# Moving the state decay and the key-product scaling of a delta-rule scan to ScalarE in its first 16 chunks

## The chip, the cores and the metric

One core of one Trainium2 chip. The metric is the device time of one launch in microseconds, the median of several runs.

## What is computed

A graph network layer (gather along 41,250 edges, two matrix products, segment sum, a gated update) is followed by a gated delta-rule layer with four experts, of which each token uses two. Only the second layer's recurrence bears on the change:

```python
def step(S, x):
    qt, kt, vt, bt, gt = x
    S = S * jnp.exp(gt)[..., None, None]
    kv = jnp.einsum('bhk,ebhkv->ebhv', kt, S)
    delta = (vt[None] - kv) * bt[..., None]
    S = S + kt[None, :, :, :, None] * delta[..., None, :]
    ot = jnp.einsum('bhk,ebhkv->ebhv', qt * scale, S)
    return (S, ot)
```

There are 8 heads, 4 experts, keys and values of 64 numbers each, and 1,250 tokens, padded to 1,280. All data are fp32.

## The kernel before, in words

The kernel is written engine by engine: each engine's instructions stand in one hand-written order, and semaphores named in the dictionary `S` tie them together. Nothing is scheduled by a tool. The scan over tokens is the last long stage. It works in 40 chunks of 32 tokens (`C`, `NC`), and each chunk in two halves `hh` of four heads. The state is a tile of 128 partitions by 1,024 numbers, `state` (it lies in `accT`), 512 for each half.

A half of chunk c goes through these steps:

1. TensorE multiplies the staged keys and queries by the state (`from_state`, L982). The key product lands in bank 4*hh and raises `ks_mm`, the query product in bank 4*hh+1 and raises `ks_mm` again.
2. VectorE scales the key product by the decay within the chunk (`residual`, L1416, table `Gam`), into the tile `ksd`, and subtracts it from the values (L1419), which raises `r_ok`.
3. TensorE multiplies the result by the inverse of the chunk's triangular system (`solve`, L999), which raises `u_mm`.
4. VectorE scales this (`update`, L1425, `up_ok`). ScalarE copies the unscaled one out for the outputs (`update_back`, L689, `u_ok`).
5. TensorE forms the addition to the state (`add_to_state`, L1013, `su_mm`). GpSimd has in the meantime multiplied the old state by the decay over the whole chunk (`decay_state`, L462, table `GamC`, 128x512 numbers in one instruction, `sd_ok`). VectorE adds the two (`new_state`, L1431, `s_ok`), which opens the next chunk.
6. For the outputs, ScalarE scales the query product (`queries_back`, L680, four instructions of 128x64, one for each expert, `qs_ok`), GpSimd adds the four (`sum_queries`, L474 and L476, `q_sum`), TensorE adds what the chunk itself contributes (`attend`, L1030, `o_mm`), and VectorE adds both (`output`, L1438, `o_ok`). ScalarE also copies the next chunk's keys and queries together once in a chunk (`stage_keys`, L664).

The triangular systems are inverted on VectorE. The first half of the systems is inverted before the scan. The second half is inverted beside it: `inverses` is a generator of 60 instructions, alternately a product (L1360) and an addition (L1363), whose width is 5*j*(31-j) numbers for j from 1 to 30. Seven values of j are done ahead, and in each of the first chunks VectorE takes three more instructions (`next(rest, None)` in `chunk`): one before `update` of half 0, one after `new_state` of half 0, one after `update` of half 1. Those 46 instructions are used up in chunk 15. VectorE's first 20 chunks are written out; the others run in a loop. ScalarE has four chunks written out, GpSimd three, TensorE four.

An instruction that waits holds up everything behind it on its engine. GpSimd, ScalarE and VectorE wait on one another in each half.

Of the kernel before, what the change touches and what calls it, by code (L numbers as in the profile page):

```python
# [9 lines left out]
ALU = mybir.AluOpType  # L10
ACT = mybir.ActivationFunctionType
# [25 lines left out]
NC = 40  # L37
# [5 lines left out]
X = 4  # L43
# [42 lines left out]
def build(nc, io):  # L86
    with ExitStack() as ctx:
# [129 lines left out]
        for name, shape in (("mx", [TT]), ("lg", [TT, X]), ("p", [TT, X]), ("gt", [TT, X, X]), ("eq", [TT, X, X])):  # L217
            n = int(np.prod(shape))
# [5 lines left out]
        for k, name in enumerate(("a", "b", "ax", "eb", "y")):  # L224
# [16 lines left out]
            "sm_mm", "ab_pre", "ab_ok", "gw_ok", "gw_in", "v_st0", "v_st1", "wo_ok",  # L241
            "dec_mm", "dec_ok", "rg_ok", "wd_ok", "kk_mm", "kk_rd", "at1_ok", "d_mm", "e_ok", "eb_ok", "lt_ok", "at_ok", "lt_st0", "lt_st1", "at_st0", "at_st1",
            "l_in0", "l_in1", "x_ok", "x_st", "x_in0", "x_in1", "kv_in0", "kv_in1", "a_in0", "a_in1", "kqs", "q_sum", "wgam_ok", *(f"{x}{hh}" for x in ("ks_mm", "qs_ok", "r_ok", "u_mm", "u_ok", "up_ok", "su_mm", "sd_ok", "s_ok", "o_mm") for hh in range(2)),
            "o_ok0", "o_ok1", "g_st", "g_in", "cn_a", "cn_b", "core_ok", "cT_mm", "cT_ok", "out_mm", "out_ok", "out_st0", "zeros", "x1_st", "x1_in", "inv", "dve2", "bn_std", "bn_pre")}
        landed = [sem(f"landed{k}") for k in range(PGN)]
        block = ctx.enter_context(nc.Block())

# [163 lines left out]
        def _(pool):  # L411
# [47 lines left out]
            def decay_state(c, hh):  # L459
                pool.wait_ge(S[f"s_ok{hh}"], c + 1)  # L460
                pool.sem_inc(S["gather_go"], 1)
                nc.gpsimd.tensor_tensor(sdec4[:, :, hh], state4[:, :, hh],  # L462
                                        GamC[:, :, bass.ds(c, 1), hh * X:(hh + 1) * X].rearrange("p s c n -> p s (c n)")[:, :, :, None]
                                        .to_broadcast([128, 2, X, DK]), ALU.mult).then_inc(S[f"sd_ok{hh}"], 1)

            def sum_queries(c, q, hh):

                if not (isinstance(c, int) and c + hh == 0):
                    pool.wait_ge(S["q_sum"], c * 4 + 2 * hh)
                pool.wait_ge(S[f"qs_ok{hh}"], c + 1)  # L470
                if not (isinstance(c, int) and c < 2):
                    pool.wait_ge(S[f"o_ok{hh}"], c - 1)
                at_ = hh * 256
                nc.gpsimd.tensor_tensor(qtmp, qss[q][:, at_:at_ + 128], qss[q][:, at_ + 128:at_ + 256], ALU.add).then_inc(S["q_sum"], 1)  # L474
                pool.wait_ge(S["q_sum"], c * 4 + (2 * hh + 1))
                nc.gpsimd.tensor_tensor(qsum[q][:, hh * 64:hh * 64 + 64], qtmp[:, 0:64], qtmp[:, 64:128], ALU.add).then_inc(S["q_sum"], 1)  # L476

            decay_state(0, 0)
            sum_queries(0, 0, 0)
            decay_state(0, 1)  # L480
            sum_queries(0, 0, 1)
            decay_state(1, 0)

            def chunk(c, q):
                sum_queries(c, q, 0)
                decay_state(c, 1)
                sum_queries(c, q, 1)
                decay_state(c + 1, 0)

            for c in (1, 2):  # L490
                chunk(c, c % 2)
            with pool.Fori(1, NC // 2 - 1) as i:
                for q in (1, 0):
                    chunk(i * 2 + (2 - q), q)
            for hh in range(2):
# [4 lines left out]
        def _(act):  # L500
# [171 lines left out]
            def queries_back(c, q, hh, n):  # L672
# [8 lines left out]
                                               scale=wGam[:, bass.ds(c, 1), g_:g_ + 1].rearrange("p c n -> p (c n)"))  # L681
                ins.then_inc(S[f"qs_ok{hh}"], 1)

            def update_back(c, q, hh, n):

                act.wait_ge(S[f"up_ok{hh}"], c + 1)
                if n >= 2:
                    act.wait_ge(S[f"o_mm{hh}"], c - 1)
                nc.scalar.activation(usb[q][:, hh * 256:(hh + 1) * 256], psum[:, 4 * hh + 2, 0:256], ACT.Copy).then_inc(S[f"u_ok{hh}"], 1)  # L689

            def chunk(c, q, n, more=True):

                if n >= 1:
                    update_back(c - 1, 1 - q, 1, n - 1)
                queries_back(c, q, 0, n)
                if n >= 1 and more:
                    stage_next(c, q)
                update_back(c, q, 0, n)
                queries_back(c, q, 1, n)

            act.wait_ge(S["wgam_ok"], 1)
            for q in range(2):
                stage_keys(q, q)
            for c in range(4):
                chunk(c, c % 2, c)
            with act.Fori(2, NC // 2 - 1) as i:
                for q in range(2):

                    chunk(i * 2 + q, q, 4)
# [370 lines left out]
        def _(v):  # L1080
# [504 lines left out]
```

## Time and profile before

| | us |
|---|---|
| median of 3 runs | 1297.69 (1297.26 to 1302.33) |
| the profiled execution: its own time | 1302.25 |
| its span, first to last instruction | 1300.4 |
| TensorE busy | 1182.2 |
| VectorE busy | 845.6 |
| ScalarE busy | 487.4 |
| GpSimd busy | 564.6 |

The profiled execution took 4.56 us more than the median, and 1.85 us of its time lie outside its span. The scan begins at 990.6 us of the span and its last state is written at 1246. Busy time is that of compute instructions; a matmul's end is modelled.

### The profile page before, as it was taken

How to read it: one execution, taken by the hardware profiler on the slowest of the kernel's cores; microseconds unless marked ns; L12 is line 12 of the kernel's file. 1: busy time of each engine (PE TensorE's matmuls, PEld its weight loads, DVE VectorE, ACT ScalarE, POOL GpSimd, SP SyncE). 2: the span in 40 equal slices, each digit the busy share in tenths (PEclk: the TensorE clock that was granted, in tenths of full speed). 3: DMA queues.
4: the chain of work that ended last, by engine and by line, in shares of the span. 5: the costliest groups of instructions: out<-in, count | busy, mean ns of one | idle time of the engine just before them, and what ended most of it. 6: DMA issues, size and time to landing. Idle time of an engine off the chain costs nothing.

```text
span 1300.4 us, 25643 instructions
## 1 busy us (share of the span) xinstructions
PE 1182.2 (91%) x8142; PEld 549.5 (42%) x8142; DVE 845.6 (65%) x1522; ACT 487.4 (37%) x1044; POOL 564.6 (43%) x695
## 2 busy tenths in 40 slices
PE   6899999999999979999999999987997666899978
PEld 3333333333333334444444555554443343555544
DVE  4566666666666630354454553699998899878886
ACT  1145554545545521122131334652212223555531
POOL 1277777777777720000000002489003566667720
PEclk9999999999999989999999989989998789999989
DMA  5488888888888851300000064278428422444421
GB/s 204 140 258 259 257 262 254 277 258 256 258 258 256 260 193 77 129 0 1 1 0 1 33 193 97 50 156 197 135 73 215 86 42 50 129 92 79 80 93 65
DMA packets 213493, 186.05 MB, mean 143 GB/s; under 512 B 146111, under 2 KB 171967, under 8 KB 213410
## 3 DMA queue, kind: packets, MB, share of 16 engines
q1 hardware_dynamic: 186050, 97.48, 27.4%
q0 software_dynamic: 25920, 84.96, 21.3%
q10 hardware_dynamic: 1440, 2.62, 0.5%
q8 instruction: 38, 0.62, 0.2%
q14 instruction: 45, 0.37, 0.1%
HBM read 153.12 MB, written 31.89 MB: 142 GB/s over the span
## 4 chain that ended last, share of the span: by engine, by line
PE 53%; DVE 14%; issue 12%; DMA 12%; POOL 5%; ACT 3%; DVEq 1%; POOLq 0%; SPq 0%; ACTq 0%
DMA arena<-P_scratch,arena 10%; PE psum L839 8%; PE psum L844 8%; PE psum L769 6%; PE psum L868 4%; DVE arena L1360 4%; POOL arena L432 3%; PE psum L1013 3%; PE psum L815 3%; PE psum L1074 3%; PE psum L1030 3%; PE psum L744 3%; PE psum L982 3%; DVE xt L1363 2%; PE psum L999 2%
## 5 line engine op out<-in xcount | busy, mean ns | idle before, releaser
L432 POOL DMA_INDIRECT arena<-P_scratch,arena x324 | 310.2, 958 | 109.2 <-issue 91.5
L769 PE MATMUL psum<-arena 128*128 128x512 f32 x648 | 313.8, 620 | 18.4 <-DVE arena L1161 17.2
L1161 DVE TENSOR_TENSOR arena<-psum,arena 128x512 f32<-128x512 f32 x324 | 219.0, 690 | 147.0 <-DMA arena<-P_scratch,arena 125.2
L529 ACT ACTIVATE arena<-arena 128x512 f32<-128x512 f32 x324 | 202.0, 629 | 214.0 <-DVE arena L1161 206.2
L769 PEld LDWEIGHTS psum<-arena 128*128 128x128 f32 x648 | 114.2, 192 | 219.2 <-DVE arena L1161 122.0
L438 POOL MEMSET accT<- 128x5120 f32 x1 | 4.4, 4364 | 321.4 <-DMA arena<-GW_scratch 321.4
L462 POOL TENSOR_TENSOR arena<-accT,arena 128x512 f32<-128x512 f32 x79 | 96.9, 1226 | 95.2 <-DVEq L1401 79.3
L868 PE MATMUL psum<-arena,hT 128*128 128x512 f32 x280 | 125.4, 607 | 2.9 <-ACT arena L653 2.9
L839 PE MATMUL psum<-arena 128*128 128x512 f32 x240 | 108.0, 593 | 0.6 <-ACT arena L548 0.6
L844 PE MATMUL psum<-arena,hT 128*128 128x512 f32 x240 | 107.9, 593 | 0.0
L782 PE MATMUL psum<-arena 128*32 128x512 f32 x648 | 86.3, 605 | 2.4 <-ACT arena L529 2.4
L868 PEld LDWEIGHTS psum<-arena,hT 128*128 128x128 f32 x280 | 54.0, 196 | 69.3 <-issue 65.9
L689 ACT ACTIVATE arena<-psum 128x256 f32<-128x256 f32 x80 | 30.7, 383 | 140.5 <-DVE arena L1425 140.5
L1013 PE MATMUL psum<-arena 32*64 32x256 f32 x632 | 55.8, 420 | 26.8 <-DVE arena L1425 16.2
L999 PE MATMUL psum<-arena,accT 64*64 64x64 f32 x1280 | 57.1, 232 | 22.8 <-issue 21.6
L680 ACT ACTIVATE accT<-psum,arena 128x64 f32<-128x64 f32 x320 | 74.0, 315 | 4.7 <-PE psum L982 3.3
L844 PEld LDWEIGHTS psum<-arena,hT 128*128 128x128 f32 x240 | 45.7, 190 | 57.3 <-issue 57.3
L839 PEld LDWEIGHTS psum<-arena 128*128 128x128 f32 x240 | 45.0, 190 | 54.3 <-issue 53.0
L474 POOL TENSOR_TENSOR arena<-accT 128x128 f32<-128x128 f32 x80 | 38.5, 481 | 66.9 <-ACT accT L680 44.0
L1215 DVE TENSOR_TENSOR arena<-psum,accT 128x1024 f32<-128x1024 f32 x10 | 12.2, 1225 | 78.6 <-PE psum L844 78.6
L999 PEld LDWEIGHTS psum<-arena,accT 64*64 64x64 f32 x1280 | 49.1, 145 | 26.5 <-issue 26.3
L1030 PEld LDWEIGHTS psum<-arena,accT 64*64 64x64 f32 x1280 | 45.9, 140 | 33.5 <-issue 33.5
(206 smaller groups left out, 1567.3 us busy)
## 6 DMA issues: line engine op xcount, KB each, us to landing
arena<-ea_T SPq DMA_DIRECT2D x27, 768.0 KB, 6.0
arena<-P_scratch,arena POOLq DMA_INDIRECT x324, 3.9
X_scratch<-xt SPq DMA_DIRECT2D x2, 2560.0 KB, 9.3
KV_scratch<-arena SPq DMA_DIRECT2D x20, 256.0 KB, 3.0
L_scratch<-arena SPq DMA_DIRECT2D x20, 256.0 KB, 3.7
A_scratch<-arena SPq DMA_DIRECT2D x20, 256.0 KB, 4.5
arena<-KV_scratch SPq DMA_DIRECT2D x80, 64.0 KB, 2.0
accT<-X_scratch SPq DMA_DIRECT2D x80, 64.0 KB, 2.2
```

The source lines that it names most:

```text
L432: nc.gpsimd.indirect_dma_start(pg[:, k % PGN, :], None, P_dram, bass.IndirectOffsetOnAxis(ap=srci[:, k:k + 1], axis=0)).then_inc(landed[k ...
L462: nc.gpsimd.tensor_tensor(sdec4[:, :, hh], state4[:, :, hh], GamC[:, :, bass.ds(c, 1), hh * X:(hh + 1) * X].rearrange("p s c n -> p s (c n ...
L529: nc.scalar.activation(rl[:, k % RLN, :], pg[:, k % PGN, :], ACT.Relu).then_inc(S["relu_ok"], 1)
L769: nc.tensor.matmul(psum[:, k % RB, :], ea[:, k // LAST % 2, (k % LAST) * TP:(k % LAST + 1) * TP], a["w1e"], start=True, stop=True).then_in ...
L782: nc.tensor.matmul(psum[W * j:W * j + W, 4, :], oh[:, b % 2, k - b * BODY, :], rl[:, k % RLN, :], start=(u % GT == 0), stop=(u == last), s ...
L839: m = nc.tensor.matmul(psum[0:TP, q + g_, :], aggT[:, k, rows_], wih[:, k, g_ * D:(g_ + 1) * D], start=(k == 0), stop=(g_ == 2 and k == KC ...
L844: m = nc.tensor.matmul(psum[0:TP, q + g_ + (g_ == 2), :], hT[:, k, rows_], whh[:, k, g_ * D:(g_ + 1) * D], start=(g_ == 2 and k == 0), sto ...
L868: m = nc.tensor.matmul(psum[:, VRING[n % 4] if n >= 0 else proj_bank(m_), :], hT[:, k, t * 128:(t + 1) * 128], proj[w][:, k, :], start=(k ...
L999: m = nc.tensor.matmul(psum[rows_, 4 * hh + 2, e * 64:(e + 1) * 64], xbd[r // 2][rows_, r % 2, g_, :], resid[rows_, g_ * 64:(g_ + 1) * 64] ...
L1013: m = nc.tensor.matmul(psum[64 * h2:64 * h2 + 64, 4 * hh + s_, 256:512], kvg[r // 2][rows_, r % 2, hh * 64:hh * 64 + 64], ups[rows_, hh * ...
L1030: m = nc.tensor.matmul(psum[rows_, 4 * hh + 3, 0:64], abd[r // 2][rows_, r % 2, g_, :], usb[r % 2][rows_, g_ * 64:(g_ + 1) * 64], start=(e ...
L1161: nc.vector.tensor_tensor(pg[:, slot, :], psum[:, k % RB, :], pg[:, slot, :], ALU.add)\
```

## The change

ScalarE gets two functions. `keys_scaled` takes over the scaling of the key product (L1416) as four instructions of 128x64 with a per-partition scale, for both halves of each of the chunks 0 to 15. `decay_state` takes over the decay of the state (L462) as eight instructions of 128x64 with a per-partition scale, in the same chunks. GpSimd keeps only the query sums there, and VectorE begins each half with the subtraction and waits for ScalarE's new semaphore `k_sc`. From chunk 16 on everything is as it was. ScalarE's and GpSimd's loops begin at chunk 16 and 17, and the chunks ahead of them are written out.

```diff
+SHARED = 16
@@ GpSimd
-            decay_state(0, 0)
-            sum_queries(0, 0, 0)
-            decay_state(0, 1)
-            sum_queries(0, 0, 1)
-            decay_state(1, 0)
+            for c in range(SHARED):
+                for hh in range(2):
+                    sum_queries(c, c % 2, hh)
+            decay_state(SHARED, 0)
...
-            for c in (1, 2):
-                chunk(c, c % 2)
-            with pool.Fori(1, NC // 2 - 1) as i:
+            chunk(SHARED, SHARED % 2)
+            with pool.Fori(SHARED // 2, NC // 2 - 1) as i:
@@ ScalarE
+            def decay_state(c, hh):
+
+                act.wait_ge(S[f"s_ok{hh}"], c + 1)
+                for s_ in range(2):
+                    for e in range(X):
+                        ins = nc.scalar.activation(sdec4[:, s_, hh, e, :], state4[:, s_, hh, e, :], ACT.Copy, scale=GamC[:, s_, c, hh * X + e:hh * X + e + 1])
+                ins.then_inc(S[f"sd_ok{hh}"], 1)
+
+            def keys_scaled(c, hh):
+
+                act.wait_ge(S[f"ks_mm{hh}"], c * 2 + 1)
+                if c:
+                    act.wait_ge(S[f"r_ok{hh}"], c)
+                for e in range(X):
+                    g_ = hh * X + e
+                    ins = nc.scalar.activation(ksd[:, g_ * 64:(g_ + 1) * 64], psum[:, 4 * hh, e * 64:(e + 1) * 64], ACT.Copy, scale=Gam[:, c, g_:g_ + 1])
+                ins.then_inc(S["k_sc"], 1)
...
-            def chunk(c, q, n, more=True):
+            def chunk(c, q, n, more=True, shared=False):
 
                 if n >= 1:
                     update_back(c - 1, 1 - q, 1, n - 1)
+                if shared:
+                    keys_scaled(c, 0)
                 queries_back(c, q, 0, n)
+                if shared:
+                    decay_state(c, 0)
                 if n >= 1 and more:
                     stage_next(c, q)
                 update_back(c, q, 0, n)
+                if shared:
+                    keys_scaled(c, 1)
                 queries_back(c, q, 1, n)
+                if shared:
+                    decay_state(c, 1)
...
-            for c in range(4):
-                chunk(c, c % 2, c)
-            with act.Fori(2, NC // 2 - 1) as i:
+            for c in range(SHARED):
+                chunk(c, c % 2, c, shared=True)
+            with act.Fori(SHARED // 2, NC // 2 - 1) as i:
@@ VectorE, residual
-                v.wait_ge(S[f"ks_mm{hh}"], c * 2 + 1)
-                nc.vector.tensor_tensor(half(ksd, hh), bank(0, hh), per_system(Gam, c, hh), ALU.mult).then_inc(S["dve2"], 1)
-                v.wait_ge(S[f"kv_in{r // 2}"], i * 64 + 64)
-                v.wait_ge(S["dve2"], c * 2 + (base4 + hh + 1))
+                if isinstance(c, int) and c < SHARED:
+                    v.wait_ge(S[f"kv_in{r // 2}"], i * 64 + 64)
+                    v.wait_ge(S["k_sc"], c * 2 + (hh + 1))
+                else:
+                    v.wait_ge(S[f"ks_mm{hh}"], c * 2 + 1)
+                    nc.vector.tensor_tensor(half(ksd, hh), bank(0, hh), per_system(Gam, c, hh), ALU.mult).then_inc(S["dve2"], 1)
...
```

What the change makes of ScalarE's order in one chunk is seen first. Before, chunk 2 reads so (L689 copies the solved update of one half out of PSUM, L680 scales the query product, L664 stages keys):

```order
L689 ACTIVATE arena<-psum 128x256 [waits up_ok1]
L680 ACTIVATE accT<-psum,arena 128x64 [waits ks_mm0,q_sum]
L680 ACTIVATE accT<-psum,arena 128x64 x3
L664 ACTIVATE arena<-arena 128x256 [waits ks_mm1]
L689 ACTIVATE arena<-psum 128x256 [waits o_mm0,up_ok0]
L680 ACTIVATE accT<-psum,arena 128x64 [waits ks_mm1,q_sum]
L680 ACTIVATE accT<-psum,arena 128x64 x3
```

With the change, the same chunk on ScalarE (L706 is the copy that was L689, L698 the new key scaling, L679 the query scaling, L688 the new decay, L663 the staging):

```order
L706 ACTIVATE arena<-psum 128x256 [waits up_ok1]
L698 ACTIVATE arena<-psum,arena 128x64 [waits r_ok0,ks_mm0]
L698 ACTIVATE arena<-psum,arena 128x64 x3
L679 ACTIVATE accT<-psum,arena 128x64 [waits ks_mm0,q_sum]
L679 ACTIVATE accT<-psum,arena 128x64 x3
L688 ACTIVATE arena<-accT,arena 128x64 [waits s_ok0]
L688 ACTIVATE arena<-accT,arena 128x64 x7
L663 ACTIVATE arena<-arena 128x256 [waits ks_mm1]
L706 ACTIVATE arena<-psum 128x256 [waits o_mm0,up_ok0]
L698 ACTIVATE arena<-psum,arena 128x64 [waits r_ok1,ks_mm1]
```

Behind the last row the second half repeats the rows 3 to 7, on its own semaphores. The key scaling of a half stands behind the copy of the other half's update, which waits for VectorE's `up_ok`.

VectorE, one chunk beside the inverses, before (L1425 is `update`, L1416 the key scaling, L1419 the subtraction, L1431 `new_state`, L1438 `output`, L1360 and L1363 inverse steps):

```order
L1425 TENSOR_TENSOR arena<-psum,arena 128x256 [waits u_mm1]
L1360 TENSOR_TENSOR arena<-ht 128x1170
L1416 TENSOR_TENSOR arena<-psum,arena 128x256 [waits ks_mm0,inv]
L1419 TENSOR_TENSOR arena<-arena 128x256 [waits dve2,kv_in1]
L1431 TENSOR_TENSOR accT<-arena,psum 128x2x256 [waits sd_ok1,su_mm1]
L1438 TENSOR_TENSOR xt<-psum,arena 128x64 [waits q_sum,o_mm0]
L1363 TENSOR_TENSOR ht<-ht,arena 128x5x18x13
L1425 TENSOR_TENSOR arena<-psum,arena 128x256 [waits u_mm0,inv]
L1416 TENSOR_TENSOR arena<-psum,arena 128x256 [waits ks_mm1]
L1419 TENSOR_TENSOR arena<-arena 128x256 [waits dve2,kv_in1]
L1431 TENSOR_TENSOR accT<-arena,psum 128x2x256 [waits sd_ok0,su_mm0]
```

And the same place with the change (L1454 is `update`, L1448 the subtraction, L1460 `new_state`, L1467 `output`, L1385 and L1388 the inverse steps):

```order
L1454 TENSOR_TENSOR arena<-psum,arena 128x256 [waits u_mm1]
L1385 TENSOR_TENSOR arena<-ht 128x1170
L1448 TENSOR_TENSOR arena<-arena 128x256 [waits k_sc,kv_in1,inv]
L1460 TENSOR_TENSOR accT<-arena,psum 128x2x256 [waits sd_ok1,su_mm1]
L1467 TENSOR_TENSOR xt<-psum,arena 128x64 [waits q_sum,o_mm0]
L1388 TENSOR_TENSOR ht<-ht,arena 128x5x18x13
L1454 TENSOR_TENSOR arena<-psum,arena 128x256 [waits u_mm0,inv]
L1448 TENSOR_TENSOR arena<-arena 128x256 [waits k_sc,kv_in1]
L1460 TENSOR_TENSOR accT<-arena,psum 128x2x256 [waits sd_ok0,su_mm0]
```

The two L1416 are gone. Each subtraction now waits for `k_sc` of ScalarE. Before one of them an inverse step stands between it and the `update` ahead of it; before the other nothing does.

## Rows read from the trace of the kernel before

**Rows 1.** Page, part 2: engines' busy share in 40 equal slices of the span, in tenths.
```profile
PE   6899999999999979999999999987997666899978
...
DVE  4566666666666630354454553699998899878886
ACT  1145554545545521122131334652212223555531
POOL 1277777777777720000000002489003566667720
```

**Rows 2.** Windows of the scan: stretch, length, then busy us (count) of each engine.
```profile
core 0: us, PE busy (x) PEld busy (x) DVE busy (x) ACT busy (x) POOL busy (x), PEclk, DMA share, GB/s
996.20:1025.03 28.83, 18.37 (x322) 10.75 (x324) 24.32 (x39) 8.24 (x34) 17.31 (x19) 0.80 0.81 144
1025.03:1078.87 53.84, 36.27 (x676) 22.03 (x678) 50.09 (x79) 16.55 (x66) 34.22 (x36) 0.85 0.25 45
1078.87:1102.94 24.07, 16.04 (x340) 9.86 (x341) 22.33 (x40) 8.33 (x34) 15.07 (x18) 0.93 0.29 55
1102.94:1123.22 20.28, 14.79 (x340) 9.02 (x341) 18.89 (x39) 8.47 (x35) 12.26 (x18) 1.00 0.30 52
1123.22:1128.35 5.13, 5.04 (x126) 3.25 (x128) 4.24 (x11) 3.06 (x13) 3.55 (x6) 1.00 0.41 70
1150.03:1240.73 90.70, 85.68 (x2020) 52.99 (x2020) 75.99 (x182) 51.66 (x199) 63.84 (x108) 1.00 0.49 99
```

**Rows 3.** Groups by line, 996.20 to 1123.22 us: count, busy us, mean ns, idle before.
```profile
L1363 DVE TENSOR_TENSOR ht<-ht,arena 128x920 f32<-128x920 f32 (+14 forms) x23 | 29.8, 1296 | 0.0
L1360 DVE TENSOR_TENSOR arena<-ht 128x990 f32<-128x990 f32 (+14 forms) x22 | 28.8, 1310 | 0.0
L1416 DVE TENSOR_TENSOR arena<-psum,arena 128x256 f32<-128x256 f32 x30 | 12.6, 420 | 1.1 <-PE psum L982 0.5
L689 ACT ACTIVATE arena<-psum 128x256 f32<-128x256 f32 x30 | 11.5, 383 | 84.7 <-DVE arena L1425 84.7
L462 POOL TENSOR_TENSOR arena<-accT,arena 128x512 f32<-128x512 f32 x30 | 45.8, 1528 | 14.7 <-DVE accT L1431 14.3 <-issue 0.2
```

**Rows 4.** Timeline of the scan's chunk 5: start us, length us, instruction.
```profile
1044.07 1.40 DVE L1360 TENSOR_TENSOR arena<-ht 128x1200 f32<-128x1200 f32 x1
...
1044.42 1.95 POOL L462 TENSOR_TENSOR arena<-accT,arena 128x512 f32<-128x512 f32 x1 [0.44 <-DVE accT L1431]
...
1045.65 0.42 DVE L1425 TENSOR_TENSOR arena<-psum,arena 128x256 f32<-128x256 f32 x1
1045.98 1.66 DVE L1363 TENSOR_TENSOR ht<-ht,arena 128x1200 f32<-128x1200 f32 x1
1046.18 0.38 ACT L689 ACTIVATE arena<-psum 128x256 f32<-128x256 f32 x1 [3.18 <-DVE arena L1425]
...
1046.76 0.93 ACT L680 ACTIVATE accT<-psum,arena 128x64 f32<-128x64 f32 x4 [0.19 <-issue]
...
1047.67 0.42 DVE L1416 TENSOR_TENSOR arena<-psum,arena 128x256 f32<-128x256 f32 x1
...
1048.20 0.42 DVE L1419 TENSOR_TENSOR arena<-arena 128x256 f32<-128x256 f32 x1
...
1048.54 0.68 DVE L1431 TENSOR_TENSOR accT<-arena,psum 128x512 f32<-128x512 f32 x1
```

**Rows 5.** ScalarE's timeline just ahead of the scan, and one piece of chunk 4.
```profile
988.65 0.71 ACT L664 ACTIVATE arena<-arena 128x256 f32<-128x256 f32 x2
...
1028.30 0.93 ACT L680 ACTIVATE accT<-psum,arena 128x64 f32<-128x64 f32 x4 [0.18 <-issue]
1029.10 0.43 ACT L664 ACTIVATE arena<-arena 128x256 f32 x1
```

**Rows 6.** Timeline around 1010 us, VectorE in chunk 1 and TensorE behind it.
```profile
1009.56 0.68 DVE L1431 TENSOR_TENSOR accT<-arena,psum 128x512 f32<-128x512 f32 x1
...
1010.15 0.21 DVE L1438 TENSOR_TENSOR xt<-psum,arena 128x64 f32<-128x64 f32 x1
1010.29 1.29 DVE L1360 TENSOR_TENSOR arena<-ht 128x1100 f32<-128x1100 f32 x1
...
1013.01 0.70 PE L999 MATMUL psum<-arena,accT 64*64 64x64 f32 x8 [2.82 <-issue]
```

**Rows 7.** GpSimd's L462 over the whole scan: duration in ns, minimum, median, maximum.
```profile
L462 POOL TENSOR_TENSOR arena<-accT,arena x79: 1034/1042/2080, 990.6 to 1242.2; 128x512 f32<-128x512 f32 x79
```

More of the change, by code:

```diff
@@ L243, in build @@
             "l_in0", "l_in1", "x_ok", "x_st", "x_in0", "x_in1", "kv_in0", "kv_in1", "a_in0", "a_in1", "kqs", "q_sum", "wgam_ok", *(f"{x}{hh}" for x in ("ks_mm", "qs_ok", "r_ok", "u_mm", "u_ok", "up_ok", "su_mm", "sd_ok", "s_ok", "o_mm") for hh in range(2)),
-            "o_ok0", "o_ok1", "g_st", "g_in", "cn_a", "cn_b", "core_ok", "cT_mm", "cT_ok", "out_mm", "out_ok", "out_st0", "zeros", "x1_st", "x1_in", "inv", "dve2", "bn_std", "bn_pre")}
+            "o_ok0", "o_ok1", "g_st", "g_in", "cn_a", "cn_b", "core_ok", "cT_mm", "cT_ok", "out_mm", "out_ok", "out_st0", "zeros", "k_sc", "x1_st", "x1_in", "inv", "dve2", "bn_std", "bn_pre")}
         landed = [sem(f"landed{k}") for k in range(PGN)]
@@ L1413, in residual @@
             def residual(c, r, i, hh):
-                v.wait_ge(S[f"ks_mm{hh}"], c * 2 + 1)
-                nc.vector.tensor_tensor(half(ksd, hh), bank(0, hh), per_system(Gam, c, hh), ALU.mult).then_inc(S["dve2"], 1)
-                v.wait_ge(S[f"kv_in{r // 2}"], i * 64 + 64)
-                v.wait_ge(S["dve2"], c * 2 + (base4 + hh + 1))
+                if isinstance(c, int) and c < SHARED:
[4 more added lines that the diff above has]
+                    nc.vector.tensor_tensor(half(ksd, hh), bank(0, hh), per_system(Gam, c, hh), ALU.mult).then_inc(S["dve2"], 1)
+                    v.wait_ge(S[f"kv_in{r // 2}"], i * 64 + 64)
+                    v.wait_ge(S["dve2"], c * 2 + (base4 - 2 * SHARED + hh + 1))
                 nc.vector.tensor_tensor(half(resid, hh), kvg[r // 2][:, r % 2, 128 + hh * DK:128 + (hh + 1) * DK][:, None, :].to_broadcast([128, X, DK]),
@@ L1467, in _ @@
                     chunk(i, r, False)
-            st.n = base4 + 2 * NC
+            st.n = base4 + 2 * (NC - SHARED)
             v.wait_ge(S["g_in"], 64)
```

## The prediction

> **What bounds the kernel now.** The page's slices [rows 1] show what each stage leans on. The scan fills slices 31 to 38. In its first third (slices 31 to 34) VectorE is at 9 tenths while ScalarE stands at 2 and GpSimd near 3 to 6; later TensorE is at 9. The windows [rows 2] put numbers to it. I cut them at VectorE's L1431 of half 0, one of which closes each chunk's first half, so a window's length is a whole number of chunk periods: chunks 1 to 3 took 28.83 us, 4 to 9 took 53.84 (8.97 each), 10 to 12 took 24.07 (8.02 each), 13 to 15 took 20.28 (6.76 each), chunk 16 took 5.13, and the 18 chunks behind 1150 took 90.70 (5.04 each). The first 15 periods, 127.02 us, are the ones beside the inverses. VectorE was busy for 24.32 + 50.09 + 22.33 + 18.89 = 115.63 us of them, 91%, ScalarE for 41.59. So the early chunks are VectorE's, and taking work from it to the idle ScalarE looks right. The change touches these chunks and, hardly, chunks 0 and 16.
>
> **What leaves VectorE and GpSimd.** VectorE loses two L1416 in a chunk, 420 ns each, 12.6 us for 30 [rows 3]. GpSimd loses L462, 1528 ns in the mean. That mean holds waiting: in rows 4 the L462 that starts 0.35 us into a VectorE inverse step lasts 1.95 us, and a step of 128x1200 that starts while L462 runs lasts 1.66 us, where one that starts free lasts 1.40. The two engines exclude each other here. If every step had paid 0.26 of 1.66 us, that would be 16% of the 58.6 us of steps [rows 3], 9 us at most.
>
> The Trainium skill, SBUF — State Buffer, section "SBUF: two separate sides", says why: VectorE and GpSimd share a port pair as an exclusive lock, taken also by a VectorE instruction with two SBUF inputs. By that rule alone taking L462 from GpSimd gives VectorE back its waits. The trace agrees (1.66 against 1.40). It is priced as a rival below.
>
> **What ScalarE gains.** In one chunk: 8 scalings of the key product and 16 of the state. Four L680, the same form as the new key scaling, take 0.93 us, and the next instruction starts 0.80 us behind their start [rows 5], so 0.20 us each. The decay reads SBUF, which no 128x64 row shows. The two bounds are 0.20 us (L680: same width, a scale for each partition, but from PSUM) and 0.28 us (two L664 in 0.71 us, the second lasting 0.43: SBUF, but 256 wide and without a scale). It shares one trait with each, so I take the middle, 0.24 us; eight are 1.92 us for a half. ScalarE's load in a chunk becomes 2 x (0.38 + 0.80 + 0.80 + 1.92) + 0.43 = **8.23 us**, from 2 x (0.38 + 0.80) + 0.43 = 2.79 now. Even at 0.20 it is 7.59. Chunks 13 to 15 now take 6.76, chunk 15 even less: there ScalarE becomes the bound whatever else happens.
>
> **The handoff.** This is the step that decides the other chunks. VectorE's L1419 now needs ScalarE, and on ScalarE the key scaling stands behind the copy L689, which waits for VectorE's own L1425. From rows 4: L1425 ends at 1046.07, L689 starts 0.11 us later and lasts 0.38, four scalings last 0.93, and a signal back is taken as 0.11 again: **1.53 us** from the end of L1425 to the subtraction. Before the subtraction of half 0 an inverse step stands in that gap. Before the one of half 1 nothing does: now L1416 fills it, 0.33 us start to start and 0.53 more to L1419.
>
> I walk one chunk on VectorE start to start, with a full step (1.40 and 0.04 to the next): L1419 0.34 [rows 4], L1431 0.59 and L1438 0.14 [rows 6], then step and L1425.
> Now: half 0 is 0.34 + 0.59 + 0.14 + 1.44 + 0.33 + 0.53 = 3.37; half 1 has one step more, 0.34 + 0.59 + 1.44 + 0.14 + 0.33 + 1.44 + 0.53 = 4.81; together 8.18.
> With the change: each half is 0.34 + 0.59 + 0.14 + 1.44 + 0.42 (all of L1425) + 1.53 = 4.46, and the third step lies inside the handoff; together 8.92.
> So the walk is 0.74 us longer, although VectorE works 0.84 us less. A handoff costs its whole length where a step covers nothing, and two steps of three stay outside it.
>
> The walk for now falls short of the measured 8.97 by 0.79: port waits, and TensorE at a granted clock of 0.80 to 0.85 [rows 2], part of the time at its lower level of 1.2 GHz. With L462 gone some of this goes, but the query sums L474 and L476 stay on GpSimd, and handoffs pass delays on. I keep 0.5 of it; nothing of it and all of it are the ends of the range.
>
> **The sum**, with steps in proportion to their width (1.40 us at 1200, 1.29 at 1100 [rows 6]):
> - Chunks 1 to 3, steps near 1.25: 8.92 - 2 x 0.15 + 0.5 = 9.1 each, 27.3. TensorE's one pause of 2.82 us in the midst of its L999 [rows 6], with no releaser, stays: 30.1 against 28.8, **+1.3**.
> - Chunks 4 to 9, steps near 1.33: 9.3 each, 55.8 against 53.8, **+2.0**.
> - Chunks 10 to 12, steps near 1.05: the walk gives 8.7, ScalarE's load 8.2, so close that they get in each other's way; 8.8 each, 26.4 against 24.1, **+2.3**.
> - Chunks 13 to 15: steps 0.9 to 0.4, the walk is under 8, ScalarE's load rules; 8.4 each, 25.2 against 20.3, **+4.9**.
> - Chunk 0, where ScalarE's 0.93 us stands before each subtraction in place of 0.42 and the decay comes later: **+1.3**. Chunk 16 starts behind ScalarE's last decay: **+0.5**.
> Together +12.3. Nothing behind chunk 16 changes: same instructions in the same order. TensorE's longer gaps could hold it at 1.2 GHz for a few us more, but in the first 15 chunks it is covered (busy 0.67 of the time). The sum is made against the profiled execution, 1302.25 us, and gives 1314.6 there; that one stood 4.56 above the median 1297.69, so for the median I say **1310.0**.
>
> **Rivals.**
> A. *Faster: ScalarE keeps ahead.* If the key scaling were ready when VectorE comes to it, VectorE would need 115.6 - 12.6 - 9 = 94 us of work and with today's 11.4 idle 105, so ScalarE's load would be the floor: 15 x 7.59 = 114 or 15 x 8.23 = 123 us against 127.0. That is 3.5 to 13 us less, 1284.6 to 1294.2, middle 1289. It is where the port rule leads: the waits given back outweigh the handoff. For it stand VectorE's 91% and ScalarE's 84.7 us of waiting for L1425 [rows 3]. Against it stands that same row: ScalarE always waits for L1425 before L689, and the scaling is behind L689. It decides from the point where VectorE's waits ahead of L1419 are under 0.4 us in a chunk. Chance 0.04.
> The Trainium skill, Perfetto Trace Analysis, section "Optimizing Scalar/DVE Operations", too speaks for it: where VectorE is saturated, moving work to ScalarE may make sense. The rule is about load, and says nothing of a handoff within a chain.
> B. *A wash.* The port relief pays for the handoff in chunks 0 to 12 and only the last three pay: 1297.7 + 4.9 = 1302.6, with a decay at 0.20 us some 2 less, 1300.7. Chance 0.09.
> C. *ScalarE's decay is much dearer.* At 0.28 us the load is 8.87 and the sum grows by some 4, 1314. At the whole 0.43 of an L664 it would be 11.3 in each of 15 chunks, 169.5 against 127.0, 1340. Against it: instructions of one engine overlap in both rows [rows 5]. Chance of over 0.30 us each: 0.04.
> D. *Code.* ScalarE and GpSimd now run 16 chunks of written-out code. If two or three pauses like the one of 2.82 us fall on ScalarE, which has no slack now, the time is 1316 to 1318. Chance 0.08.
> That the change doesn't do what it says I leave out: the order shows both moves.
>
> **The numbers.** The forecast has 0.75, its bounds (0 to 0.79 kept, 0.20 to 0.28 us) reach from 1302 to 1320; with D the range is **1302 to 1321**, which leaves out A, half of B and the dear end of C. A measurement of this kernel tells 0.5%, 6.5 us, from no change: slower by more is 0.75 + 0.08 + 0.04 = 0.87, within is B, 0.09, faster is A, 0.04.
>
> **What would show it.** L1431 to L1431 of one half in chunks 4 to 9 should be 9.1 to 9.5 us, in 13 to 15 about 8.3. VectorE should show an idle time of 1 to 1.5 us ahead of the subtraction of half 1 once a chunk, released by ScalarE's scaling, and ScalarE should be 85 to 95% busy in the last of these chunks. L462's mean should fall to 1.04 us, the median over the whole scan [rows 7]. The decays should stand 0.20 to 0.28 us apart. The prediction is wrong if the subtraction's wait is short, or if the chunks before 10 come out under 8.9 us.

## The result, and the profile after

| | kernel before | with the change |
|---|---|---|
| median of 5 runs, us | 1298.96 (1297.26 to 1302.33) | 1303.96 (1300.82 to 1304.79) |
| ratio | | 1.0034, 95% interval 1.0021 to 1.0048 |
| profiled execution: time, span | 1302.25, 1300.4 | 1300.82, 1298.8 |

By the ratio the change costs 4.4 us (0.34% of 1299; 2.7 to 6.2 by the interval); the two medians differ by 5.0. A second timing, 12 runs of the changed kernel against 31 of the kernel before, gave 1.0021 (1.0005 to 1.0037). The forecast was 12.3 us, a median of 1310.0. The sign held, the size did not: 1303.96 lies at the low end of the range of 1302 to 1321, and 0.34% is less than the 0.5% that I had called no change.

The page of the changed kernel, part 2, answers to [rows 1]. ScalarE has gone from 2 and 3 to 9 tenths in slices 32 to 34, VectorE has fallen from 9 to 7 in slice 34:

```profile
PE   6899999999999979999999999986897676799978
...
DVE  4566666666666630254544563599997887688886
ACT  1154555445555521122231334652215999855531
```

The windows of the changed kernel, cut at the same instruction of the same chunks as [rows 2] (chunks 1 to 3, 4 to 9, 10 to 12, 13 to 15, 16, and the 18 behind 20), with length, then busy us and count of each engine:

```profile
core 0: us, PE busy (x) PEld busy (x) DVE busy (x) ACT busy (x) POOL busy (x), PEclk, DMA share, GB/s
996.43:1022.17 25.74, 18.28 (x336) 10.93 (x336) 20.50 (x33) 24.36 (x106) 10.11 (x12) 0.87 0.89 158
1022.17:1074.87 52.70, 38.17 (x672) 22.05 (x672) 43.60 (x67) 48.74 (x211) 21.33 (x24) 0.81 0.25 47
1074.87:1099.70 24.83, 15.60 (x337) 9.46 (x336) 18.93 (x35) 24.03 (x107) 8.71 (x12) 1.00 0.28 54
1099.70:1123.54 23.84, 15.39 (x336) 9.30 (x336) 14.62 (x35) 23.82 (x108) 5.92 (x12) 1.00 0.25 44
1123.54:1129.08 5.54, 5.13 (x112) 3.10 (x112) 4.69 (x11) 4.97 (x21) 3.60 (x6) 1.00 0.39 74
1149.07:1239.78 90.71, 85.58 (x2020) 52.96 (x2020) 76.10 (x181) 51.88 (x200) 63.86 (x108) 1.00 0.48 98
```

Three things are to be seen. In chunks 13 to 15 ScalarE is busy 23.82 of 23.84 us: it is the bound, 7.95 us a chunk. In chunks 4 to 9 nobody is full (ScalarE 92%, VectorE 83%). And the 18 late chunks take what they took. A reader who sums these rows against [rows 2] finds, though, that the first 15 periods take 127.11 against 127.02: the profiled execution of the changed kernel isn't slower in the scan at all, while the median is. The next section begins with that.

VectorE's groups in 996.43 to 1123.54 us (L1388 and L1385 are the inverse steps, L1448 the subtraction; idle before and its releaser last). They answer to [rows 3]:

```profile
L1388 DVE TENSOR_TENSOR ht<-ht,arena 128x920 f32<-128x920 f32 (+14 forms) x23 | 27.8, 1210 | 0.0
L1385 DVE TENSOR_TENSOR arena<-ht 128x990 f32<-128x990 f32 (+14 forms) x22 | 26.3, 1195 | 0.0
L1448 DVE TENSOR_TENSOR arena<-arena 128x256 f32<-128x256 f32 x31 | 13.2, 426 | 30.3 <-ACT arena L698 29.8
```

VectorE lost 12.6 us of work (the multiplications) and the 45 inverse steps became 4.5 us shorter (54.1 against 58.6), and it now waits 29.8 us for ScalarE. GpSimd's decay, where it is left, no longer meets anything: its longest is now 1.05 us, where [rows 7] has 2.08.

```profile
L463 POOL TENSOR_TENSOR arena<-accT,arena x47: 1036/1042/1047, 1125.0 to 1241.0; 128x512 f32<-128x512 f32 x47
```

One handoff in chunk 5, timeline of VectorE and ScalarE (start us, length us):

```profile
1046.62 0.42 DVE L1454 TENSOR_TENSOR arena<-psum,arena 128x256 f32<-128x256 f32 x1
1047.08 0.38 ACT L706 ACTIVATE arena<-psum 128x256 f32<-128x256 f32 x1
...
1047.36 0.92 ACT L698 ACTIVATE arena<-psum,arena 128x64 f32<-128x64 f32 x4
...
1048.14 0.96 ACT L679 ACTIVATE accT<-psum,arena 128x64 f32<-128x64 f32 x4
1048.38 0.42 DVE L1448 TENSOR_TENSOR arena<-arena 128x256 f32<-128x256 f32 x1 [1.34 <-ACT arena L698]
```

L1454 (`update`) ends at 1047.04, the subtraction starts at 1048.38. The handoff is there, 1.34 us long, not 1.53: L698 starts 0.28 us after L706, not 0.38. ScalarE's next instruction starts before the last has ended.

### The profile page after: what moved, and what is told of

It is laid out like the page before. It is cut to its first block, busy times and chain, and to the rows that moved or that the text cites. A ratio compares the mean times of both kernels' runs of the same rounds, so it can differ in the third digit from the quotient of the medians.

```text
span 1298.8 us, 25667 instructions
## 1 busy us (share of the span) xinstructions
PE 1178.9 (91%) x8142; PEld 545.9 (42%) x8142; DVE 828.4 (64%) x1490; ACT 572.0 (44%) x1428; POOL 531.0 (41%) x663
## 4 chain that ended last, share of the span: by engine, by line
PE 57%; DMA 13%; issue 10%; DVE 9%; ACT 6%; POOL 4%; DVEq 1%; POOLq 0%; SPq 0%; ACTq 0%
DMA arena<-P_scratch,arena 11%; PE psum L893 9%; PE psum L864 8%; PE psum L869 8%; PE psum L794 5%; PE psum L840 3%; PE psum L1038 3%; POOL arena L433 3%; PE psum L1099 3%; PE psum L1055 3%; PE psum L769 3%; PE psum L1007 3%; PE psum L1024 2%; DVE arena L1186 2%; ACT arena L528 2%
## 5 line engine op out<-in xcount | busy, mean ns | idle before, releaser
L794 PE MATMUL psum<-arena 128*128 128x512 f32 x648 | 311.6, 617 | 19.4 <-DVE arena L1186 18.2
L1038 PE MATMUL psum<-arena 32*64 32x256 f32 x632 | 54.8, 412 | 29.8 <-DVE arena L1454 15.2
L679 ACT ACTIVATE accT<-psum,arena 128x64 f32<-128x64 f32 x320 | 76.4, 346 | 0.7
L688 ACT ACTIVATE arena<-accT,arena 128x64 f32<-128x64 f32 x256 | 66.6, 422 | 0.0
L1007 PE MATMUL psum<-accT,arena 64*32 64x256 f32 x1280 | 57.7, 409 | 3.1 <-issue 1.9
L1448 DVE TENSOR_TENSOR arena<-arena 128x256 f32<-128x256 f32 x80 | 37.1, 464 | 34.7 <-ACT arena L698 31.9
L1055 PEld LDWEIGHTS psum<-arena,accT 64*64 64x64 f32 x1280 | 45.5, 139 | 32.5 <-issue 32.5
```

The source lines that it names most:

```text
L794: nc.tensor.matmul(psum[:, k % RB, :], ea[:, k // LAST % 2, (k % LAST) * TP:(k % LAST + 1) * TP], a["w1e"], start=True, stop=True).then_in ...
L1007: m = nc.tensor.matmul(psum[at_:at_ + 32, 4 * hh + w_, 0:256], kqs[q][64 * h2:64 * h2 + 64, 2 * hh + s_, 1 - w_, :], state[64 * h2:64 * h2 ...
L1038: m = nc.tensor.matmul(psum[64 * h2:64 * h2 + 64, 4 * hh + s_, 256:512], kvg[r // 2][rows_, r % 2, hh * 64:hh * 64 + 64], ups[rows_, hh * ...
L1055: m = nc.tensor.matmul(psum[rows_, 4 * hh + 3, 0:64], abd[r // 2][rows_, r % 2, g_, :], usb[r % 2][rows_, g_ * 64:(g_ + 1) * 64], start=(e ...
```

## The experiments

All are timed against the kernel before on the same chip; a gain or loss in us is worked out from the ratio. **Two theories** stood at the start. Theory 1: the key scaling on ScalarE costs through the handoff, the decay on ScalarE gains through the port, and in the late chunks both together overfill ScalarE. Theory 2, the rival: ScalarE's load and its instructions' overhead are the only cost, the handoff is not. For the profiles there was a question ahead of both.

**Which profile to compare with.** The kernel before was run again unchanged, and so was the changed one.

> The kernel before, unchanged, timed against itself and profiled a second time. It tells whether the two pauses in the first profile (2.82 us on TensorE in chunk 2, 1.69 us on VectorE at the entry of its loop, chunk 20) belong to each execution or to some. If to each: chunks 1 to 3 take 28.8 us again, chunk 20 takes 6.7, the time is near 1302. If to some: chunks 1 to 3 about 26.0, chunk 20 about 5.0, the time near 1298. The ratio of the times should be 1.000.

> The changed kernel, unchanged, profiled a second time: the first profile (1300.8 us) is the fastest of its five runs, the others lie 2.4 to 4 us above it. Theory 1 (pauses come and go in both kernels, and the first profile of this one had none): the chunks 0 to 19 as before, and one pause of 2 to 3 us somewhere, time 1303 to 1305. Theory 2 (ScalarE's order costs more in most executions): chunks 13 to 15 above 8.0 us each. Ratio to the kernel before 1.002 to 1.005.

Before: 1300.30 against 1299.13, ratio 1.0001 (0.9985 to 1.0018). Its second profile has a pause of 4.03 us in chunk 2, in TensorE's timeline in the midst of L999 just as in [rows 6], but none at chunk 20:

```profile
1008.90 0.69 PE L999 MATMUL psum<-arena,accT 64*64 64x64 f32 x8 [1.41 <-issue]
1013.62 0.69 PE L999 MATMUL psum<-arena,accT 64*64 64x64 f32 x8 [4.03 <-issue]
```

The changed kernel's second profile has no pause in the scan; its windows are those of the first within 0.3 us, and the execution took 1302.43 us. Of the 1.6 us that it took more, 1.35 lie ahead of chunk 0's state. So neither theory of that text came out as it stood: there was no pause of 2 to 3 us, and chunks 13 to 15 took 7.95 us each, not over 8.0. A third profile of the kernel before followed later:

> A third profile of the kernel before. Two profiled executions had a pause of 2.8 and 4.5 us on TensorE in chunk 2, though the medians of the unprofiled runs fit a scan without it (149.2 us from chunk 0's state to chunk 20's). If the pause is there again, profiled executions of this kernel have it as a rule; without it chunks 1 to 3 take 26 us and the time is near 1298.

(The 4.5 us in this text should be 4.03, as the timeline above shows.) The third has only 0.15 us of idle time at that place, and the execution took 1297.44 us. Its windows, cut as before:

```profile
995.93:1021.74 25.81, 17.49 (x324) 10.22 (x326) 24.15 (x39) 8.10 (x33) 16.61 (x18) 0.87 0.95 170
1021.74:1075.76 54.02, 35.30 (x676) 21.41 (x678) 50.11 (x78) 16.84 (x68) 34.42 (x36) 0.87 0.24 45
1075.76:1099.88 24.12, 17.29 (x340) 10.30 (x341) 22.46 (x40) 8.39 (x34) 15.25 (x18) 0.86 0.29 54
1099.88:1120.56 20.68, 16.14 (x340) 9.56 (x341) 19.00 (x40) 8.60 (x35) 12.33 (x18) 0.92 0.29 51
```

So the pause belongs to some executions. The first profile of the kernel before had caught 2.82 us of it in chunk 2 and 1.69 us of waiting at chunk 20. This third one is the profile to compare with: from chunk 0's state to chunk 20's it takes 150.0 us, the changed kernel 152.6 and 152.9. That is +2.6 to +2.9, and chunk 0 ahead of it adds 1.3 (below): it agrees with both timings. Less their pauses the other two profiles of the kernel before come to 149.3 and 150.2 us. Single stretches scatter more: chunks 4 to 9 took 53.8, 54.7 and 54.0 us in the three, chunks 10 to 12 24.1, 24.7 and 24.1, chunks 13 to 15 20.3, 20.0 and 20.7. What follows from a stretch of one profile holds to about half a microsecond.

**The two halves of the change apart.** Keys only leaves the decay with GpSimd; decay only leaves the key scaling with VectorE.

```diff
 # keys only: ScalarE's chunk, and GpSimd's order as in the kernel before
-                if shared:
-                    decay_state(c, 0)
...
-                if shared:
-                    decay_state(c, 1)
```

> Half of the change: ScalarE scales the key product in chunks 0 to 15, the decay stays with GpSimd everywhere. Theory 1 (the handoff VectorE, ScalarE, VectorE costs, the decay on ScalarE pays): slower than before, and slower than the whole change in chunks 1 to 9 (9.1 to 9.4 us each in place of 8.8), but faster in chunks 13 to 15 (7.0 to 7.7 in place of 7.9), because ScalarE is no longer full; together +4 to +8 us against the kernel before. Theory 2 (the handoff is cheap, ScalarE's load is what costs): faster than before by some 5 us, since VectorE loses 12.6 us of work and ScalarE has room.

```diff
 # decay only: ScalarE's chunk, and residual() as in the kernel before
-                if shared:
-                    keys_scaled(c, 0)
...
-                if shared:
-                    keys_scaled(c, 1)
```

> The other half: ScalarE decays the state in chunks 0 to 15, VectorE scales the key product itself as before. Theory 1: the decay on ScalarE takes GpSimd's long instruction out of VectorE's way and stands on no chain, so faster than before: 8.3 to 8.5 us in chunks 4 to 9 in place of 9.0, and -5 to -10 us in all, 1289 to 1294. Theory 2 (the port waits are not worth it, 16 instructions on ScalarE delay its copies and query scalings): within 2 us of before or slower.

Keys only: 1304.00, ratio 1.0033 (1.0016 to 1.0050). Decay only: 1293.36, ratio 0.9949 (0.9929 to 0.9969), and on another chip 0.9956 (0.9940 to 0.9973). By the ratios one half of the change loses 4.3 us, the other gains 6.6. The stretches, in us, from each one's windows; the last column is the sum of the five:

| chunks | 1-3 | 4-9 | 10-12 | 13-15 | 16 | sum |
|---|---|---|---|---|---|---|
| neither (third profile) | 25.8 | 54.0 | 24.1 | 20.7 | 5.1 | 129.8 |
| keys only | 26.9 | 55.1 | 24.7 | 21.4 | 5.1 | 133.2 |
| decay only | 25.1 | 51.6 | 23.0 | 18.2 | 6.3 | 124.3 |
| both (the change) | 25.7 | 52.7 | 24.8 | 23.8 | 5.5 | 132.7 |

In chunks 4 to 9 the two halves add up: the keys cost 1.1 us in both pairs (54.0 to 55.1, 51.6 to 52.7), the decay saves 2.4 in both. That the pairs agree so closely is luck, given the scatter of this stretch. In chunks 13 to 15 they don't: the keys alone cost 0.7, the decay alone saves 2.5, and together they cost 3.2 where the sum would be a gain of 1.7. Those 4.9 us are ScalarE's load: 7.95 us a chunk with both. Keys only leaves it room, decay only hardly. The windows of 13 to 15 of keys only and of decay only show it, ScalarE busy 13.03 of 21.42 and 17.75 of 18.20:

```profile
1102.73:1124.15 21.42, 15.39 (x336) 9.30 (x336) 16.21 (x34) 13.03 (x58) 11.91 (x18) 1.00 0.28 49
...
1096.05:1114.25 18.20, 14.95 (x340) 9.19 (x342) 16.72 (x40) 17.75 (x77) 5.28 (x12) 0.99 0.33 58
```

In decay only ScalarE goes from one instruction to the next without a gap through chunks 14 and 15, a half in 2.96 us start to start and 0.31 for the staging, 6.23 a chunk, while the chunks take 5.82 and 5.65. It falls behind, and chunk 16 pays with 6.3 us in place of 5.1. ScalarE there (start, length):

```profile
1110.89 0.41 ACT L706 ACTIVATE arena<-psum 128x256 f32<-128x256 f32 x1
1111.16 0.97 ACT L679 ACTIVATE accT<-psum,arena 128x64 f32<-128x64 f32 x4
1111.94 2.07 ACT L688 ACTIVATE arena<-accT,arena 128x64 f32<-128x64 f32 x8
1113.85 0.47 ACT L663 ACTIVATE arena<-arena 128x256 f32<-128x256 f32 x1
1114.16 0.43 ACT L706 ACTIVATE arena<-psum 128x256 f32<-128x256 f32 x1
```

The decay's gain is seen in the inverse steps. VectorE's groups beside the inverses, first of keys only, then of decay only (which has all of VectorE's work of the kernel before):

```profile
L1386 DVE TENSOR_TENSOR ht<-ht,arena 128x920 f32<-128x920 f32 (+14 forms) x23 | 31.2, 1356 | 0.0
L1383 DVE TENSOR_TENSOR arena<-ht 128x990 f32<-128x990 f32 (+14 forms) x22 | 30.4, 1383 | 0.0
...
L1446 DVE TENSOR_TENSOR arena<-arena 128x256 f32<-128x256 f32 x31 | 13.2, 426 | 23.2 <-ACT arena L700 22.8
```
```profile
L1384 DVE TENSOR_TENSOR ht<-ht,arena 128x920 f32<-128x920 f32 (+14 forms) x23 | 26.6, 1157 | 0.0
L1381 DVE TENSOR_TENSOR arena<-ht 128x990 f32<-128x990 f32 (+14 forms) x22 | 24.7, 1123 | 0.0
```

The same 45 steps take 61.6 us with GpSimd's decay beside them and handoffs between, 58.6 in the kernel before, and 51.3 with the decay on ScalarE: 7.3 us less. In the third profile of the kernel before, the steps of chunks 4 to 9 that a decay of GpSimd overlaps last up to 1.91 us; in decay only the longest that no instruction of GpSimd overlaps lasts 1.40. Keys only has VectorE waiting 22.8 us for ScalarE's scaling although ScalarE is idle half the time: theory 2's forecast of 5 us faster falls here.

**The handoff shortened.** ScalarE scales the key product ahead of the copy, so that the copy (0.28 us) leaves the handoff. Loads stay.

```diff
-                    update_back(c - 1, 1 - q, 1, n - 1)
                 if shared:
                     keys_scaled(c, 0)
+                if n >= 1:
+                    update_back(c - 1, 1 - q, 1, n - 1)
...
-                update_back(c, q, 0, n)
                 if shared:
                     keys_scaled(c, 1)
+                update_back(c, q, 0, n)
```

> The whole change, but in each half ScalarE scales the key product before it copies the other half's update, not behind it. All instructions and all loads stay the same; only the handoff from VectorE's update to its subtraction no longer has the copy in it (0.11 + 0.28 us of 1.34). Theory 1 (the handoff bounds the chunks 1 to 10, ScalarE's load of 7.9 us the others): chunks 1 to 10 fall from 8.8 to about ScalarE's load, 7.8 to 8.1 us each, chunks 13 to 15 stay at 7.9, VectorE's wait for the key scaling shrinks to under half; about 8 to 10 us faster than the change as it is, some 1292 to 1295. Theory 2 (ScalarE's load and its instructions' overhead alone bound all chunks): nothing moves, within 1.5 us of the change.

1297.89, ratio 0.9996 (0.9985 to 1.0007): level with the kernel before, so 3 to 5 us better than the change, a third to a half of the 8 to 10 that were expected. Its windows of chunks 4 to 9 and 13 to 15:

```profile
1022.83:1072.57 49.74, 37.18 (x686) 22.09 (x682) 43.03 (x67) 47.77 (x212) 22.44 (x24) 0.82 0.27 49
...
1096.23:1119.89 23.66, 15.38 (x336) 9.30 (x336) 14.04 (x34) 23.66 (x110) 6.64 (x12) 1.00 0.26 45
```

8.3 us a chunk in place of 8.8 in the first, unchanged 7.9 in the last. So the handoff did bound the middle chunks, and theory 2, by which nothing would move, falls a second time. But ScalarE is then at 96%, and VectorE's wait for it hardly shrinks (27.2 us against 29.8, where under half was expected): one bound gave way to the next.

**A step in each handoff.** VectorE's first step of a chunk goes behind the update of half 0.

```diff
-                if rest:
-                    next(rest, None)
                 update(c, 0)
+                if rest:
+                    next(rest, None)
                 residual(c, r, i, 1)
```

> The whole change, with VectorE's first inverse step of each chunk moved from ahead of the update of half 0 to behind it, so that a step lies in both handoffs. Theory 1 in its simple form (a handoff costs nothing where a step covers it): VectorE's waits of 1.3 us ahead of the subtraction vanish and the chunks 1 to 10 fall to 8.0. In the finer form (the solve on TensorE, so far covered by this step, now shows up ahead of the update): only 0.2 to 0.4 us a chunk are gained, 8.5 us each in chunks 2 to 9, and the wait goes from the subtraction to the update; 2 to 4 us faster than the change. Theory 2: nothing moves.

1302.01, ratio 1.0033 (1.0018 to 1.0047): no gain in the time, where the finer form said 2 to 4 us. The profile has 51.4 us for chunks 4 to 9, 0.2 less a chunk than the change, as the finer form says, and what VectorE waits for has moved:

```profile
DVE arena L1448 <- ACT arena L698: 21.5, 24, 2.1
DVE arena L1454 <- PE psum L1024: 6.8, 8, 3.7
```

The wait for the scaling falls from 29.8 to 21.5, and 6.8 us of waiting for TensorE's solve appear ahead of the update. The longest of them, 3.7 us, contains a pause of 3.1 us of TensorE in chunk 2, so this profile is not clean; the other seven waits come to 3.1 us. In the kernel as changed this step was covering the solve: a step covers one wait or the other here, not both.

**Fewer chunks.** The whole change with `SHARED = 12`.

> The whole change with SHARED = 12 in place of 16. Theory 1 (in chunks 13 to 15 ScalarE's load of 7.9 us rules, which VectorE's work no longer hides): the chunks 12 to 15 go back to 7.3, 6.7, 6.4 and 5.1 us and so on as in the kernel before, 4 to 5 us faster than the change, level with the kernel before or up to 1 us below it. Theory 2 (the loss comes from the handoff in the first chunks): under 2 us of change.

1297.06, ratio 0.9997 (0.9986 to 1.0008). Chunks 13 to 15 take 20.2 us in place of 23.8 and the scan is 4.2 us shorter than the change's. The 4 to 5 us that theory 1 expected came. So the late chunks carry the loss, and with 12 the change is worth nothing either way.

**Versions that beat both.** The decay on ScalarE in chunks 0 to 15, and the key scaling, ahead of the copy, in chunks 0 to 9 only.

```diff
+KEYS = 10
...
+                if shared and c < KEYS:
+                    keys_scaled(c, 0)
...
-                if isinstance(c, int) and c < SHARED:
+                if isinstance(c, int) and c < KEYS:
```

> A candidate: the key scaling on ScalarE only in chunks 0 to 9, ahead of the copy as in the keys-first kernel, and the decay on ScalarE in chunks 0 to 15. By theory 1 the chunks 1 to 10 take 7.8 to 8.1 us (ScalarE's load), the chunks 11 to 15 what the decay-only kernel shows there (7.7 down to 5.6). Together about 2 to 3 us below the decay-only kernel (1293.4): 1290 to 1292. If it is above 1294, the key scaling on ScalarE has a cost that the handoff and the load don't explain.

1291.24, ratio 0.9955 (0.9939 to 0.9971). Beside decay-only and a shorter decay-only on one chip:

> The decay-only kernel again, now on the same chip as the mixed one, to rank the two. Profiles of both show scans (chunk 0's state to chunk 20's) of 144.5 and 141.3 us. If the profile's difference is real, this one is 2 to 3.5 us behind the mixed kernel; if the key scaling on ScalarE gives nothing, they are within 1 us. Both 5 to 8 us ahead of the kernel before.

> The mixed kernel again (key scaling on ScalarE, ahead of the copy, in chunks 0 to 9; decay on ScalarE in chunks 0 to 15): 1290 to 1292, 2 to 3.5 us ahead of decay-only by its profile.

> Decay-only with SHARED = 14. In the decay-only kernel chunk 16 took 6.3 us against 5.1 before, because ScalarE's last decays delay it; with 14 that falls to 5.1, but chunks 14 and 15 meet GpSimd's decay again (6.6 and 6.4 in place of 5.8 and 5.6). So nothing to gain: within 1.5 us of decay-only. A gain over 2 us would say that ScalarE's load already costs in the last chunks.

| | median us | ratio to before | 95% interval |
|---|---|---|---|
| decay only, 16 chunks | 1293.58 | 0.9956 | 0.9940 to 0.9973 |
| decay only, 14 chunks | 1293.47 | 0.9942 | 0.9929 to 0.9955 |
| mixed | 1291.12 | 0.9935 | 0.9917 to 0.9952 |

The mixed kernel is the fastest in the medians, by 2.4 us, though the intervals overlap. Its scan in the two profiles takes 141.3 and 141.5 us, that of decay only 144.5 and 145.2; the 145.2 hold a pause of TensorE of 2.3 us in chunk 2. So about 3 us of difference stand in the profiles, and the times alone don't settle it. With 14 chunks nothing is gained: chunk 16 falls from 6.3 to 5.2, chunks 13 to 15 rise from 18.2 to 19.95.

## Why the prediction was wrong in size

The parts were all there (handoff, relief at the port, ScalarE's load), but the balance of the first two came out the other way. In chunks 1 to 9 the forecast had the handoffs cost more than the relief gives back, +3.3 us; they cost less, -1.4. **The step that failed is the walk of one chunk**, which made the key scaling on ScalarE 0.74 us a chunk dearer, where the runs have 0.18. The other terms were of the right sign, and those of ScalarE's load too high. Measured against the third profile of the kernel before:

| term | forecast | measured |
|---|---|---|
| chunk 0 (from its first matmul to its state) | +1.3 | +1.3 (5.87 against 4.60) |
| chunks 1 to 3 | +1.3 | -0.1 |
| chunks 4 to 9 | +2.0 | -1.3 |
| chunks 10 to 12 | +2.3 | +0.7 |
| chunks 13 to 15 | +4.9 | +3.2 |
| chunk 16 | +0.5 | +0.4 |
| together | +12.3 | +4.2 |

The forecast for chunk 0 was good: 4.60 us in the second and third profile of the kernel before, 5.87 and 5.86 with the change. The first profile of the kernel before has 5.47, with TensorE's first group of 16 matmuls at 1.11 us in place of 0.67. For chunks 13 to 15 the other two profiles of the kernel before (20.3 and 20.0 us) would give +3.6 and +3.8.

**The handoff** was put at 1.53 us and is 1.34. I had added the copy's length of 0.38; the next instruction starts 0.28 behind it, 0.26 when ScalarE is full. The signal to ScalarE takes 0.04 in the timeline above where [rows 4] has 0.11; the four scalings and the signal back took 0.92 and 0.10, as forecast. Two handoffs in a chunk are 0.38 us, over 9 chunks 3.4 us. This is the largest part of the step that failed.

**What the walk left out.** With the measured handoff its excess would be 0.74 - 0.38 = 0.36 us a chunk; keys only shows 1.1 us over 6 chunks, 0.18. In these six chunks two things stand behind most of the rest; with them the excess would be 0.25. VectorE's idle time ahead of `new_state`, mostly for TensorE, is gone where ScalarE scales the keys (0.0 in keys only and in the change), and the walk had none of it in either kernel. In chunks 4 to 9 of the third profile of the kernel before it is 2.0 us, 0.33 a chunk, and the same in decay only:

```profile
L1431 DVE TENSOR_TENSOR accT<-arena,psum 128x512 f32<-128x512 f32 x12 | 8.2, 682 | 2.0 <-PE psum L1013 1.7
```

Against it, the 18 inverse steps grew by 1.3 us (27.5 to 28.8) from the kernel before to keys only, and by 1.2 from decay only to the change, 0.2 a chunk. What lengthens them wasn't tested.

**The relief at the port** is 0.40 us a chunk by the pairs of the table (2.4 us over 6 chunks). The walk gave back 0.29 (0.5 kept of 0.79). The sum did not quite follow it: it took 1.33 us for a step in the changed kernel only. With the same steps the walk for now is 8.18 - 3 x 0.07 = 7.97, which leaves 1.00 unexplained, and keeping 0.5 gives back 0.50; the excess is then 0.81. So the forecast for chunks 4 to 9 was +0.81 - 0.50 = +0.31 a chunk, and the runs have +0.18 - 0.40 = -0.22. The relief was sized well; the key scaling was not. The 9 us "at most" for all steps was no upper bound, as it came from one step of 1.66 us and another in the same profile lasts 1.94; 7.3 were found.

**ScalarE's load** was put at 8.23 us, plus 0.2 for the chunk's length. Measured: 7.95, 0.45 less, 1.4 us over three chunks. The price of a decay instruction, the middle of two rows, was exact: eight stand 0.239 us apart. Nothing in the two rows said that it had to be the middle, so that is luck. Again the copy and the staging were counted by their length (0.38 and 0.43), while the next instruction starts 0.27 and 0.30 behind them here:

```profile
1103.84 2.06 ACT L688 ACTIVATE arena<-accT,arena 128x64 f32<-128x64 f32 x8
1105.75 0.45 ACT L663 ACTIVATE arena<-arena 128x256 f32<-128x256 f32 x1
1106.05 0.42 ACT L706 ACTIVATE arena<-psum 128x256 f32<-128x256 f32 x1
1106.32 0.97 ACT L698 ACTIVATE arena<-psum,arena 128x64 f32<-128x64 f32 x4
```

Two copies and one staging are 0.35 of the 0.45 us. The Trainium skill, ScalarE: Activation LUTs, section "What ACT_TABLE_LOAD costs", says that back-to-back activations overlap by about 93 ns; the trace has 0.38 less 0.28, 0.10.

**The clock.** TensorE's granted clock in chunks 4 to 9 is 0.81 with the change and 0.87 in the third profile before, and 1.00 in chunks 10 to 15 against 0.86 and 0.92. The first lost nothing that shows: VectorE has no wait for TensorE in these chunks of the changed kernel, so TensorE is covered there, as forecast.

**Rivals.** A, faster because ScalarE keeps ahead, fell: the wait ahead of the subtraction is 29.8 us over 15 chunks, 2 us each, far above its 0.4. B, a wash, came closest: +4.9 in the last three chunks and nothing before, where +3.2 there and +1.0 in the rest were found. It had the mechanism that decided: the port pays for the handoffs in the first chunks (chunks 1 to 12 together: -0.7), and the last three pay. I gave it 0.09 because I had let the walk's 0.74 stand as the least that the key scaling costs. C fell with 0.239 us. D did not show: two profiles of the changed kernel have no pause of 2 us in the scan. That such pauses come from code is what the last section finds too, for TensorE.

**What the forecast said would show** did: idle time ahead of the subtraction of half 1, released by the scaling (1.34 us in the timeline above), ScalarE full in the last chunks, the decays 0.24 us apart, L462's mean at 1.04. The test that it named for itself, chunks before 10 under 8.9 us, came out against it: 8.6 in chunks 1 to 3, 8.8 in 4 to 9.

## What to carry to other kernels

Cost a series of small instructions on a busy engine by start to start, never by length: here the difference was 0.1 us for each copy and staging, and about 3 of the 8 us by which the sum was too high. In this scan the work that stood on no chain was worth moving to the idle engine (the decay, a gain of 6.6 us), until that engine was full. The work that the donor had to wait for at once was not (the key scaling, a loss of 4.3), even though the donor was the bound; with a shorter handoff and only where the other engine has room, as in the mixed kernel, it seems to pay after all. Split such a change before judging it. And a profiled execution may hold a pause that the median doesn't: compare at least two profiles of the same kernel before taking stretches from them.

## What was not expected of the hardware

TensorE paused in the midst of one matmul group in chunk 2: for 2.8 and 4.0 us in two of three profiles of the kernel before, for 3.1 in the one of step-between, for 2.3 in the second of decay only. In three more (the third of the kernel before, keys first, the first mixed one) it idled 0.15 to 0.9 us at the same place, in the other seven not at all. The profile names no releaser. The DMA engines were at 9 tenths or more, moving about 200 GB/s, but they were so in profiles without the pause as well, and the pause is there with GpSimd's decay and without it, so neither explains it. The DMA view of the pause has one packet of 16 KB of a queue of the kind "instruction":

```profile
q1 hardware_dynamic: 1253, 0.63, 117.1%
q8 instruction: 1, 0.02, 2.6%
```

This packet settles it as far as the traces go. TensorE stops between the 8th and the 9th of the 16 matmuls of one solve, always the same one, and the packet starts at another time in each execution. In the seven profiles with idle time the 9th matmul starts 2.8 to 3.1 us behind the packet's start (2.99 us in the first, 1010.02 to 1013.01). In the seven without, the packet had started 4.1 us or more ahead of it. So TensorE waits there for its next piece of code when that comes late. No run moved the code or the packet, so this is read from 14 profiles and not from an experiment. Why the packet is early or late isn't known, nor how often the timed executions had the pause. With the pause in two of three profiles of the kernel before and in none of two of the changed one, the medians may understate what the change costs.

ScalarE's lengths grow when it is full: the same 128x64 decay lasts 0.37 to 0.65 us, at an unchanged distance of 0.239 from start to start. A busy sum of lengths (48.74 of 52.70 us) therefore does not say how much room is left.
